# All stages behind the attention layers in one block, with a deeper pipeline of relation products

**Trace summary.** How to read it: one execution, slowest core, us unless ns; L and a number is a source line. 1 busy time by engine, 2 the same in 40 slices (tenths; PEclk the granted TensorE clock), 3 DMA queues, 4 the chain that set the end, 5 groups by cost and what they waited for, 6 DMA issues and landing times. The chain is left out here.

```text
span 4939.4 us, 63313 instructions
## 1 busy us (share of the span) xinstructions
PE 2643.8 (54%) x20860; PEld 2435.4 (49%) x20861; DVE 2246.4 (45%) x3184; ACT 610.4 (12%) x1251; POOL 3575.5 (72%) x3534
## 2 busy tenths in 40 slices
PE   3955236454646446464464643666663333466676
PEld 3842036354645446364463643366663333366666
DVE  6999358742786328862288722311114111131112
ACT  1817100110002100021100210200002000010001
POOL 7777777777777777777777776177773777567775
PEclk9959656785668666686565865755555555555555
DMA  1000033112421124211242212311122111211112
GB/s 38 4 2 2 2 89 114 48 54 51 126 89 52 53 50 133 85 52 53 48 142 77 78 52 45 117 51 53 53 52 41 53 53 53 42 54 52 53 53 49
DMA packets 161321, 292.19 MB, mean 59 GB/s; under 512 B 66770, under 2 KB 94940, under 8 KB 161116
## 3 DMA queue, kind: packets, MB, share of 16 engines
q0 software_dynamic: 109824, 199.76, 17.6%
q1 hardware_dynamic: 51292, 89.61, 5.3%
HBM read 263.10 MB, written 25.60 MB: 58 GB/s over the span
## 5 line engine op out<-in xcount | busy, mean ns | idle before, releaser
L1187 POOL DMA_INDIRECT held<-table,tsrc x1760 | 1758.4, 999 | 536.2 <-issue 535.3
L1244 PE MATMUL ps<-rows_of,member 128*125 128x128 f32 x2544 | 850.7, 467 | 675.1 <-DMA rows_of<-table,mark 325.9
L1244 PEld LDWEIGHTS ps<-rows_of,member 128*125 128x125 f32 x2544 | 635.8, 326 | 699.4 <-issue 699.3
L1244 PE MATMUL ps<-held,member 128*125 128x128 f32 x3520 | 611.5, 344 | 676.8 <-DVE held L1220 530.8
L1244 PEld LDWEIGHTS ps<-held,member 128*125 128x125 f32 x3520 | 560.1, 249 | 698.2 <-issue 698.2
L1547 PE MATMUL ps<-scores_src,y 125*128 125x100 bf16 x5376 | 447.0, 251 | 240.1 <-DVE y L1492 232.1
L1220 DVE TENSOR_TENSOR held<-held,ps 128x1024 f32<-128x1024 f32 (+2 forms) x228 | 269.0, 1180 | 663.2 <-DMA held<-table,tsrc 663.2
L1187 POOL DMA_INDIRECT rows_of<-table_rel,place_of x416 | 398.8, 959 | 222.9 <-issue 126.4
L1187 POOL DMA_INDIRECT rows_of<-table,tsrc x440 | 418.5, 951 | 189.1 <-issue 133.5
L1214 DVE TENSOR_TENSOR member<-group_of,ps 128x1000 f32<-128x1000 f16 (+1 forms) x108 | 124.9, 1158 | 914.4 <-PE ps L1247 462.2
L1187 POOL DMA_INDIRECT rows_of<-table,mark x416 | 393.0, 945 | 187.2 <-issue 126.5
(11 more groups left out here) (411 smaller groups left out, 3329.2 us busy)
## 6 DMA issues: line engine op xcount, KB each, us to landing
h<-place_list SPq DMA_DIRECT2D x112, 512.0 KB
held<-table,tsrc POOLq DMA_INDIRECT x1760, 2.5
table_rel<-stage SPq DMA_DIRECT2D x25, 512.0 KB, 2.6
rows_of<-table,tsrc POOLq DMA_INDIRECT x440
rows_of<-table_rel,place_of POOLq DMA_INDIRECT x416
rows_of<-table,mark POOLq DMA_INDIRECT x416
by_source<-pair,row_of POOLq DMA_INDIRECT x325
table<-h SPq DMA_DIRECT2D x24, 192.0 KB
```

The costliest lines, as they stand in the source:

```text
L1187: nc.gpsimd.indirect_dma_start(rows[n % slots][:, b * D:(b + 1) * D], None, table, bass.IndirectOffsetOnAxis(ap=index[:, i + b:i + b + 1], ...
L1244: last = nc.tensor.matmul(k.ps[0:L, bass.ds(to_acc[b], D)], one, rows[n % slots][:, b * D:(b + 1) * D], start=False, stop=False, skip_grou ...
```

**Starting point.**

| what | before |
|---|---|
| median of three runs | 4936.03 us |
| the profiled execution: its own time, its span | 4941.13 us, 4939.4 us |
| busy share: PE, DVE, ACT, POOL | 54%, 45%, 12%, 72% |
| last matmul of the attention layers' sweep ends | 3074.78 us |
| first instruction of the relation stage (POOL) starts | 3077.63 us |
| relation products, 3097 to 3182 us: PE, DVE, ACT busy | 66.68, 34.28, 25.42 us |
| granted TensorE clock there; in 3173.5 to 3179 us alone | 0.82; 1.00 |
| first gather from the relations' table starts | 3185.01 us |
| last matmul of that sweep ends; next stage's first DVE instruction starts | 3720.06 us; 3722.24 us |
| last matmul of the last sweep ends; result stage's first DVE instruction starts | 4906.95 us; 4907.49 us |

**Task.**

```python
x = layernorm(x + four_attention_layers(x))
# relations: h[r] = x @ W[r], r of 8; sum h[edge_type, col] over the edges of a row, / degree
x = layernorm(x + (layernorm_gamma_beta(agg) + bias + x @ weight_self_loop))
# neighbours: mean of x over the neighbours
out = relu(x @ Wl + bl + agg @ Wr + br)
x = layernorm(x + out / (norm(out) + 1e-6))
# self and neighbours
x = layernorm(x + (concat([x, mean_of_neighbours]) @ W.T + b))
```

**Modification.** The four stages become sequences per engine, and one block runs all of them. Where a block began, VectorE now waits on the semaphore of the last sweep. In the relation stage the memset of x goes ahead of those of the stage buffers; the products use three pairs of banks in place of two, transposed trios one bank in place of two and four lifted buffers in place of two, the self product bank 1 in place of 6; the first trio is added and centred ahead of the other trios' evictions out of PSUM; trio q is evicted four rounds after it is added in place of two; TensorE transposes two trios ahead of its products in place of one.

```diff
-def relations_layer(k):
-    def halves(g):
-        at = 1024 * (1 + g % 2)
+def relation_halves(k, g):
+    at = 1024 * (1 + g % 3)
+LAG = 4
 # GpSimd
-            k.pool_step(pool, nc.gpsimd.memset(k.eps[:, :], 1e-5))
-            for n in range(STAGES):
-                k.pool_step(pool, nc.gpsimd.memset(k.stage[n][96:P, :], 0.0))
-            nc.gpsimd.memset(k.x[96:P, :, :], 0.0).then_inc(k.pool_done.sem, 1)
+    nc.gpsimd.memset(k.eps[:, :], 1e-5).then_inc(k.pool_done.sem, 1)
+    pool.wait_ge(k.pool_done.sem, k.pool_done.at(1))
+    nc.gpsimd.memset(k.x[96:P, :, :], 0.0).then_inc(k.pool_done.sem, 1)
+    for n in range(stages):
+        pool.wait_ge(k.pool_done.sem, k.pool_done.at(2 + n))
+        nc.gpsimd.memset(k.stage[n][96:P, :], 0.0).then_inc(k.pool_done.sem, 1)
 # VectorE
-            for q in range(TRIOS):
-                last = ...
-            ch(dve, last)
-            dve.sem_inc(k.emptied.sem, 1)
-            dve.wait_ge(k.pool_done.sem, k.pool_done.at(1))
-            for q in range(TRIOS + 2):
-                if q < TRIOS:
-                    ch(dve, nc.vector.tensor_tensor(y[:, trio(q), :], y[:, trio(q), :], z[:, trio(q), :], ALU.add))
-                    centre(k, dve, y, q)
-                if 1 <= q <= TRIOS:
-                    norm(q - 1)
-                if q >= 2:
-                    evict(q - 2)
+    ch(dve, attended(0))
+    add(0)
+    for q in range(1, TRIOS):
+        last = attended(q)
+    ch(dve, last)
+    dve.sem_inc(k.emptied.sem, 1)
+    dve.wait_ge(k.pool_done.sem, k.pool_done.at(2))
+    for q in range(1, TRIOS + LAG):
+        if q < TRIOS:
+            add(q)
+        if q <= TRIOS:
+            norm(q - 1)
+        if q == LAG:
+            dve.wait_ge(k.pool_done.sem, k.pool_done.at(2 + stages))
+        if q >= LAG:
+            evict(q - LAG)
 # ScalarE
-                if q >= 2:
-                    act.wait_ge(k.multiplied.sem, k.multiplied.at(trio(q - 2).stop + q - 1))
-                lift_trio(k, act, k.xt[q % 2], q % 2, q)
+        if q >= 4:
+            act.wait_ge(k.multiplied.sem, k.multiplied.at(trio(q - 4).stop + q - 3))
+        k.nc.scalar.copy(k.xt[q % 4][:, 0:L * trio_size(q)], turned_in(k, 0, q)).then_inc(k.lifted.sem, 1)
-            for q in range(TRIOS + 2):
+    for q in range(TRIOS + LAG):
+        if q < TRIOS:
+            act.wait_ge(k.centred.sem, k.centred.at(q + 1))
+            spread(k, act, y, q, 1.0 / D, k.eps[0:L, :])
+        if 1 <= q <= TRIOS:
+            lift(q - 1)
+        if q == LAG:
+            act.wait_ge(k.pool_done.sem, k.pool_done.at(2 + stages))
+        if q >= LAG:
+            evict(q - LAG)
 # TensorE
-                if q >= 2:
-                    pe.wait_ge(k.lifted.sem, k.lifted.at(q - 1))
-                transpose_trio(k, pe, x, q % 2, q)
+        if q:
+            pe.wait_ge(k.lifted.sem, k.lifted.at(q))
+        transpose_trio(k, pe, x, 0, q)
-                    if g >= 2:
-                        pe.wait_ge(k.first_half.sem, k.first_half.at(g - 1))
-                        pe.wait_ge(k.second_half.sem, k.second_half.at(g - 1))
+            if g >= 3:
+                pe.wait_ge(k.first_half.sem, k.first_half.at(g - 2))
+                pe.wait_ge(k.second_half.sem, k.second_half.at(g - 2))
-                multiply_trio(k, pe, xt, k.w_self, 6, q)
+        multiply_trio(k, pe, xt, k.w_self, 1, q)
-            turn(0)
-            for q in range(TRIOS):
-                if q + 1 < TRIOS:
-                    turn(q + 1)
-                multiply(q)
+    turn(0)
+    turn(1)
+    for q in range(TRIOS):
+        if q + 2 < TRIOS:
+            turn(q + 2)
+        multiply(q)
+    pe.wait_ge(k.taken.sem, k.taken.at(TRIOS))
 # neighbours, self and neighbours, result: the same instructions; VectorE's begin with
+    dve.wait_ge(k.swept.sem, k.swept.at(0))
 # one block
 def other_layers(k, out):
-    relations_layer(k)
-    neighbours_layer(k)
-    self_and_neighbours_layer(k)
-    result_of_layers(k, out)
+    with nc.Block() as block:
+        @block.vector
+        def _(dve):
+            every_layer(dve, relations_vector, neighbours_vector, self_and_neighbours_vector, result_vector)
+        ...
-        k.xt = [sb(f"xt{b}", [D, TRIO * L]) for b in range(2)]
+        k.xt = [sb(f"xt{b}", [D, TRIO * L]) for b in range(4)]
```

More of the change, by code:

```diff
@@ new lines, in relation_halves, with relations_gpsimd @@
+def relation_halves(k, g):
+    at = 1024 * (1 + g % 3)
+    return [k.ps[0:L, at + 512 * n:at + 512 * (n + 1)] for n in range(2)]
+LAG = 4
+def relations_gpsimd(k, pool):
+    nc = k.nc
+    stages = len(k.stage)
+    nc.gpsimd.memset(k.eps[:, :], 1e-5).then_inc(k.pool_done.sem, 1)
[4 more added lines that the diff above has]
+        nc.gpsimd.memset(k.stage[n][96:P, :], 0.0).then_inc(k.pool_done.sem, 1)
+    pool.wait_ge(k.pool_done.sem, k.pool_done.at(2 + stages))
+    for n in range(stages):
+        pool.wait_ge(k.tabled[n].sem, k.tabled[n].at(16 * len(range(n, G, stages))))
+    sweep_gpsimd(k, pool, k.rows, k.table_rel, k.skind, cuts(KS))
@@ new lines, in relations_sync, with relations_vector, attended, add @@
+def relations_sync(k, sp):
+    stages = len(k.stage)
+    table = k.table_rel.rearrange("(l g r) f -> l g (r f)", l=P, r=REL)
+    sp.wait_ge(k.pool_done.sem, k.pool_done.at(2 + stages))
+    for g in range(G):
+        sp.wait_ge(k.first_half.sem, k.first_half.at(g + 1))
+        sp.wait_ge(k.second_half.sem, k.second_half.at(g + 1))
+        sp.dma_start(table[:, g, :], k.stage[g % stages][:, :]).then_inc(k.tabled[g % stages].sem, 16)
+def relations_vector(k, dve):
+    nc, ch = k.nc, k.dve_step
+    stages = len(k.stage)
+    x, y, z, w = k.x[0:L, :, :], k.y[0:L, :, :], k.z[:, :, :], k.w[:, :, :]
+    def attended(q):
+        g = trio(q)
+        return nc.vector.tensor_tensor(
+            z[:, g, :].rearrange("p g (e c) -> p (g e) c", c=C),
+            k.ps[0:L, g.start * D:g.stop * D].rearrange("p (a c) -> p a c", c=C),
+            col(k.r100[:, g.start * HEADS:g.stop * HEADS], C), ALU.mult)
+    def add(q):
+        ch(dve, nc.vector.tensor_tensor(y[:, trio(q), :], y[:, trio(q), :], z[:, trio(q), :], ALU.add))
+        centre(k, dve, y, q)
+    def norm(q):
+        g = trio(q)
+        dve.wait_ge(k.rooted.sem, k.rooted.at(q + 1))
+        ch(dve, nc.vector.reciprocal(k.square_of[:, g], k.square_of[:, g]))
+        nc.vector.tensor_tensor(x[:, g, :], y[:, g, :], col(k.square_of[:, g], D), ALU.mult).then_inc(
+            k.normed.sem, 1)
+    def evict(q):
+        for n in range(trio_size(q)):
+            g = TRIO * q + n
+            dve.wait_ge(k.multiplied.sem, k.multiplied.at(g + q + 1))
+            if g >= stages:
+                dve.wait_ge(k.tabled[g % stages].sem, k.tabled[g % stages].at(16 * (g // stages)))
+            nc.vector.tensor_copy(k.stage[g % stages][0:L, 4 * D:], relation_halves(k, g)[1]).then_inc(
+                k.second_half.sem, 1)
+        dve.wait_ge(k.multiplied.sem, k.multiplied.at(trio(q).stop + q + 1))
+        nc.vector.tensor_copy(w[:, trio(q), :], result_in(k, 1, q).rearrange("p (g f) -> p g f", f=D)).then_inc(
+            k.taken.sem, 1)
+    total(k, lambda ins: ch(dve, ins))
+    ch(dve, attended(0))
[14 more added lines that the diff above has]
+            evict(q - LAG)
+    dve.wait_ge(k.multiplied.sem, k.multiplied.at(G + TRIOS + 1))
+    for n in range(2):
+        ch(dve, nc.vector.tensor_copy(k.w_cat_t[:, n * D:(n + 1) * D], k.ps[:, 512 * n:512 * n + P]))
+    dve.sem_inc(k.taken.sem, 1)
+    ch(dve, nc.vector.tensor_tensor(k.beta[0:L, :], k.beta[0:L, :], k.bias1[0:L, :], ALU.add))
+    ch(dve, nc.vector.tensor_tensor(k.bias_l[0:L, :], k.bias_l[0:L, :], k.bias_r[0:L, :], ALU.add))
+    def beside(n):
+        if n == 10:
+            ch(dve, nc.vector.tensor_tensor(w, w, x, ALU.add))
+        if n == 14:
+            ch(dve, nc.vector.tensor_tensor(w, w, row(k.beta[0:L, :], G), ALU.add))
+    sweep_vector(k, dve, k.rows, k.sloc, cuts(KS), False, beside)
@@ new lines, in relations_scalar, with lift, evict @@
+def relations_scalar(k, act):
+    nc = k.nc
+    stages = len(k.stage)
+    y = k.y[0:L, :, :]
+    def lift(q):
+        act.wait_ge(k.turned.sem, k.turned.at(q + 1))
+        if q >= 4:
+            act.wait_ge(k.multiplied.sem, k.multiplied.at(trio(q - 4).stop + q - 3))
+        k.nc.scalar.copy(k.xt[q % 4][:, 0:L * trio_size(q)], turned_in(k, 0, q)).then_inc(k.lifted.sem, 1)
+    def evict(q):
+        for n in range(trio_size(q)):
+            g = TRIO * q + n
+            act.wait_ge(k.multiplied.sem, k.multiplied.at(g + q + 1))
+            if g >= stages:
+                act.wait_ge(k.tabled[g % stages].sem, k.tabled[g % stages].at(16 * (g // stages)))
+            nc.scalar.copy(k.stage[g % stages][0:L, 0:4 * D], relation_halves(k, g)[0]).then_inc(k.first_half.sem, 1)
+    act.wait_ge(k.pool_done.sem, k.pool_done.at(1))
+    for q in range(TRIOS + LAG):
[8 more added lines that the diff above has]
+            evict(q - LAG)
```

(332 more changed lines are left out.)

314 lines of the change are left out of this document (11 added, 303 removed).

**Effect.** The kernel now needs 0.68% less time.

The kernel takes 4903.1 us (median of four runs, 4901.37 to 4904.73) against 4935.48 us for the runs of before beside it (4933.84 to 4937.59). The ratio is 0.9932, with a 95% interval of 0.992 to 0.9943: 32.4 us less. The profiled execution took 4903.6 us with a span of 4901.9 us; that of before had 4941.13 us and 4939.4 us.

A forecast was written before the change was run, and what follows sets the result against it. The prediction took GpSimd's gathers to pace the untouched sweeps, and the stages between to lie wholly on the path to the end. Start 4, products 22 and boundaries 3 summed to 29 us gained: 4907 us, between 4898 and 4920.

The forecast's parts named there:

- This step: Relation products: TensorE's 2.98 us wait for a normalised trio goes, with normalising four trios ahead; products had taken 10 us a trio.
- the remark that twelve matmul instructions needed 6.54 us where 5.33 us would do: Relation products: after its wait TensorE needed 6.54 us for a trio's twelve matmul instructions, which take 5.33 us without slow ones.
- The new wait: Relation products: ScalarE evicts trio q only after lifting trio q+3, so TensorE waits about 1.2 us, six times, 7 us.
- The start: Start of the relation stage: nothing waits for x's memset, three transposes precede the first product, near 3093: 4 us gained.
- the term of 3 us for the three block boundaries: Boundaries between stages: a semaphore wait in place of a block's end should give back 3 us over three.
- The window's gain: First relation product to last eviction: about 85 us before, 63 us after, 22 us gained.
- 3 us for slow matmuls: Relation products: an allowance of 3 us for slow matmuls within the predicted window of 63 us.
- The six transposes: Relation products: TensorE's six transposes, put at 3.5 us within the predicted window of 63 us.
- The way to the other side: Relation products: engines lock into a slower round, TensorE at lower clock, 13 us a trio, kernel 4950 us; chance of slower 0.02.

**Why the prediction was right in its mechanism, and where its terms were off.**

**The main cause of the measured 32.4 us is that the relation stage normalises its trios well ahead of the products, so that TensorE no longer waits for them.** The window from the first relation product to the last eviction fell from 84.9 to 60.2 us. With the old pipeline of products put back and everything else kept, the window was 84.3 us again and the kernel took 4922.07 us in place of 4903.1 us, which is 12.2 us less than before in place of 32.4 us. This step was predicted: about 10 us a trio, of which a 3 us wait for a normalised trio goes. Measured were seven waits for a normalised trio, five of 3.0 us, one of 2.2 and one of 1.1 us, 18.1 us in all, and none is left. The lead has two parts: evictions come four rounds behind in place of two, and TensorE transposes two trios ahead in place of one. They were not run apart.

**About half of that gain is TensorE's clock.** The prediction had it only in the remark that twelve matmul instructions needed 6.54 us where 5.33 us would do. That trio was the cheapest of the slow ones: seven of the eight full trios took 6.54 to 7.93 us, and in the changed kernel only the first was slow, at 6.92 us. In the window, idle time fell by 11.5 us and busy time by 13.2 us, the granted clock rising from 0.82 to 0.97; less than 1 us of the 13.2 us is a trio of transposes that now stands ahead of the window. Before, the clock was full up to a wait of 3.0 us, and half (1.2 of 2.4 GHz) for 2.8 us behind it; behind another such wait it was half for some 6 us. That the waits lowered it was shown by filling them with products that nobody reads, in the kernel with the old pipeline: the clock rose to 0.99, twelve instructions took 5.32 us, the window fell by 11.0 us, and the kernel fell from 4922.07 to 4914.74 us, though the transposes of five of the seven trios still came 3.0 us behind the self product of the trio before, and those of the other two, whose waits had been shorter than the filling, no sooner than before. Why the kernel got less than the window is open; 2.0 us came back between the last eviction and the first gather. The Trainium skill says in "TensorE: Matmul & The Clock Gate", section "Part 1: The HAM clock gate", that TensorE's default is the throttled clock and activity releases it. The trace of before agrees, with half clock behind the waits of 3.0 us; the traces add that not every wait costs the clock, which stayed full behind 1.1 us in the changed kernel.

**The new wait came as predicted.** ScalarE lifts a trio before it evicts an earlier one, and the transposes that the lift needs stand behind the products, so TensorE was to wait about 1.2 us six times. It waited six times, five times 1.1 us and once 0.9 us, 6.4 us in all. With the two operations of ScalarE exchanged the waits were gone, the window was 52.4 us and the kernel took 4891.15 us. That is 43.1 us less than the runs of before beside it; 2.4 us of it lie in the sweeps and later stages, for no known reason.

**Lead, not banks.** Three pairs of banks with the old lead left the window at 84.8 us and the kernel at 4920.72 us; the new lead with two pairs, ScalarE evicting first, had a window of 54.2 us and 4894.73 us. In the changed kernel's own order the third pair is needed all the same, and not for speed. ScalarE's evictions of a trio stand behind a lift whose transposes stand behind all products of that trio; with two pairs, the trio's third product would wait for the first one's bank, and each would wait for the other for ever. That follows from the code and was not run.

**The start was sized well as a net, 4 us predicted and 4.5 us measured.** It is a gain and a cost: with the old number of transposed trios the first product came 6.8 us earlier than before, and the extra trio of transposes ahead of it takes 2.3 us back. The early memset of x and the early first trio were not run apart.

**The step that failed is the term of 3 us for the three block boundaries.** They gave 5.4 us. The prediction rested on two of them, 2.2 and 0.5 us, and gave the third nothing more than the rest of a rounded sum; in the trace of before it is the largest, 2.8 us. With a semaphore in their place each gap was 0.04 us. With four blocks in the changed kernel the gaps were 2.17, 2.81 and 0.53 us again and the kernel took 4906.3 us.

**The window's gain was under-sized by 2.7 us** (22 predicted, 24.7 measured). The prediction set aside 3 us for slow matmuls, but the short waits did not lower the clock, so that only the first trio's products ran slowly, 6.92 us in place of 5.31 us, which is 1.6 us. The six transposes took 2.7 us in place of 3.5 us. The rest is rounding. Together the terms came to 29 us (4907 us forecast) against 34.6 us; 0.5 us was lost before the first gather and some 0.9 us in the sweeps and later stages, whose work is the same, which gives the 33.2 us of the profiles and 32.4 us of the medians.

**The way to the other side did not open.** The strongest rival was that the engines lock into a round of 13 us a trio at the lower clock, which would have given 4950 us. The round is 7.46 us, at a granted clock of 1.00 from the second trio on.

**What to carry to other kernels.**

When an engine waits for its producer once in every round, let the producer run ahead, and look then at the order of the operations on the engine in between: here the lead was worth 25 us of window and the order of two ScalarE operations another 8 us; a third pair of banks was worth 2 us with the better order, and with the other order the code could not do without it. Price a wait of TensorE with the slow matmuls behind it, and read them in every round and not in one; in this stage 11.5 us of removed idle time brought about 12 us of faster matmuls. Read each block boundary for itself, from the last matmul to the first instruction behind: they ranged from 0.5 to 2.8 us.

**What the runs showed of the hardware.**

Useless work in a wait can pay: 2.7 us of products that nobody reads, in each of the seven waits, five of them of 3.0 us, made the kernel 7.3 us faster, for the clock stayed up (0.99 in place of 0.82). Waits differ in what follows: behind those of 3.0 us the clock was half for 2.8 us in one case and for some 6 us in another, behind one of 2.2 us it was full for 1 us and half after that, and behind those of 1.1 us, in the kernel before and in the changed one, it stayed full. Stores of 512 KB kept pace at 241 GB/s over the window of 52.4 us, in the kernel whose ScalarE evicts first, with a median of 2.6 us from issue to landing.
